# Attention scores from one projection per batch: queries and keys spread by role through a DRAM image, six rotating score banks

## The chip, the core and the metric

One core of a Trainium2 chip runs the whole program. The metric is the device time in microseconds of that core, median of several runs. The engines are TensorE (PE, with PEld for its weight loads), VectorE (DVE), ScalarE (ACT), GpSimd (POOL) and SyncE (SP), which here only issues DMAs. Each runs its own instructions in order and waits on semaphores.

## What is computed

A pre-norm block on x of shape (32, 256, 128), float32: 32 batches of 256 rows.

```python
x = x + attn(layernorm(x));  x = x + moe(layernorm(x))
# attn: 16 heads of 8 dims, scores / sqrt(8), causal
bias = slopes[:, None, None] * minimum(pos[None, :] - pos[:, None], 0)
attn = softmax(where(causal, Q @ K^T / sqrt(8) + bias, -inf));  out = (attn @ V) @ W_O.T
# moe: 8 experts, the best two of each row, their weights by a softmax of two logits
y += w_e * ((silu(xn @ W1a_e + b1a_e) * (xn @ W1b_e + b1b_e)) @ W2_e + b2_e)
```

## The kernel before

The program has two parts. The first does attention and routing, batch by batch, and scatters the normalised rows to their experts in DRAM. The second (from about 808 us of the profile on) runs 39 slots of 512 rows through their experts, and then mixes the two results of each row. Only the first part is changed.

**Scores.** A batch has four chunks c of four heads g. Head g of a chunk has 32 of the 128 partitions. One matmul makes the scores of several heads at once: the stationary operand is dense (all four heads of a chunk), the moving one is block-diagonal, so head g's columns hold zeros in the rows of the other heads. Each score tile is 128x512 and fills one PSUM bank. Scores are made twice: `scores_for_max` (dense queries `qs`, block-diagonal keys `km`) gives the row maxima, and `scores_for_exp` (dense keys `ks`, block-diagonal queries `qm`, with the maxima written into two of its rows) gives the transposed scores that ScalarE exponentiates. Each tile is a float32r matmul and a bf16 matmul that adds the causal mask (L811/L812, L815/L817, L828/L829, L832/L835).

**Roles.** To keep float32 precision in the float32r matmuls, each operand has its high part and its low part. Before, the projection weights `wq` and `wk` are widened by the host, so that a head's 32 partitions hold its 8 dims three times, and `project` (L799, after a bf16 matmul L798 with position rows) makes each chunk's 128 partitions from the inputs. ScalarE copies the bank rounded (`hi`, L460 for keys and L484 for queries), VectorE's `stack` (L539) subtracts it in the rows that are to hold the low part, VectorE's `masked_keys` (L547, four copies) spreads the keys into `km`, and GpSimd's `masked_queries` (L372, four copies) spreads the queries into `qm`. All this is done per half batch.

**Order.** A half batch is a step of `iteration(i, h, even)`, written out by hand per engine: h = 0 and 1 are the halves of batch i (two chunks each). In step (i, h) TensorE makes the scores for the maxima of batch i + 1 and the scores for the exponentials of batch i in turn, as groups u = 0, 1, 2 of two tiles; in between it projects, transposes the maxima (L907), weighs values (`weigh_values`, L845/L848: 0.79 us a call, two calls a half), transposes the weighted sums (L974) and the normalised outputs (`on`, L927), multiplies by W_O (L949) and transposes the next inputs (L981). On even batches h = 1 also transposes four row tiles (L856) and runs the router (L862); on odd batches h = 0 has twelve small picking steps on VectorE, and h = 1 counts rows. Loops over batches 6 to 27 hold two batches per turn; the rest is written out.

**Banks.** Of eight PSUM banks, `s1` has two (maxima) and `s2` two (exponentials), and X[0] to X[3] hold all else: X[0] weighted values, X[1] keys and transposed sums, X[2] queries and maxima, X[3] values, outputs, router. In group u a tile waits until the tile two before it in its own pair has been read (`max_ready` from VectorE, `exp_ready` from ScalarE). SP issues four small DMAs per half (L328), which put the maxima into `qm`.

Of the kernel before, what the change touches and what calls it, by code (L numbers as in the profile page):

```python
# [15 lines left out]
def build_program(nc, x_in, wq_in, wk_in, wv_in, wo_in, const_f32, const_bf16, ln_w_in, wg_in, bg_in, w1a_in, b1_in,  # L16
# [36 lines left out]
    with ctx:  # L53
# [8 lines left out]
        cf = sb("cf", [P, 3 + P], fp32)  # L62
        minus_half, lo_rows_q, lo_rows_k = cf[:, 0:1], cf[:, 1:2], cf[:, 2:3]
        ident = cf[:, 3:3 + P]
        mv_all = sb("mv_all", [P, TILES, 2], fp32)
        xs_dram = nc.dram_tensor("expert_inputs", [(E * REGION + EMPTY_TILES) * CHUNK, ROW], fp32, kind="Internal").ap()
        ys_dram = nc.dram_tensor("expert_outputs", [2 * TILES * P + (EMPTY_TILES + E) * CHUNK, D], fp32, kind="Internal").ap()
        w1 = sb("w1", [P, E, 2, F], fp32)
# [22 lines left out]
        with ExitStack() as part_a:  # L91
# [3 lines left out]
            wq = sba("wq", [P, NC, P], fp32)  # L95
            wk = sba("wk", [P, NC, P], fp32)
            wv = sba("wv", [P, D], fp32)
            wo = sba("wo", [P, D], fp32)
            cb = sba("cb", [P, P + 8 * P + S + 2 * NC * P], bf16)
# [3 lines left out]
            pos_rows = cb[:, 9 * P:9 * P + S]  # L103
            const_q = cb[:, 9 * P + S:9 * P + S + NC * P].rearrange("p (c m) -> p c m", c=NC)
            const_k = cb[:, 9 * P + S + NC * P:].rearrange("p (c m) -> p c m", c=NC)
# [7 lines left out]
            hi = sba("hi", [P, 2, 2, S], fp32r)  # L113
            qs = sba("qs", [P, NC, S], fp32r)
            ks = sba("ks", [P, 2, NC, S], fp32r)

            qm = [sba(f"qm{i}", [P, NC, NG, S], fp32r) for i in range(2)]
# [3 lines left out]
            parts = sba("parts", [P, NT, NG, 2, 2], fp32r)  # L121
            maxT = sba("maxT", [4 * NG, 2, S], fp32r)
            pk0 = sba("pk0", [P, 2, NG, S], fp32)
# [61 lines left out]
            s1 = part_a.enter_context(nc.psum_tensor("s1", [P, 2, 512], fp32))  # L185
            s2 = part_a.enter_context(nc.psum_tensor("s2", [P, 2, 512], fp32))


            X = [part_a.enter_context(nc.psum_tensor(f"x{i}", [P, 512], fp32)) for i in range(4)]


            x_loaded = sem("x_loaded")
            rest_loaded = sem("rest_loaded")
# [10 lines left out]
            km_ready = sem("km_ready")  # L204
            qm_ready = sem("qm_ready")
            v_ps = sem("v_ps")
            v_ready = sem("v_ready")
            hi_k = sem("hi_k")
            hi_q = sem("hi_q")
            proj_k = sem("proj_k")  # L210
            proj_q = sem("proj_q")
            stack_k = sem("stack_k")
# [1163 lines left out]
```

## Time and profile before

| | us |
|---|---|
| median of 3 runs | 1240.3 (1239.42 to 1240.45) |
| the profiled execution | 1238.6, of which its span is 1236.7 |
| first part: first input transposed on TensorE | 11.92 |
| first score tile, and first tile of step (0, 0) | 20.09 and 38.98 |
| end of step (31, 1) | 752.40 |
| first gather of the second part | 808.1 |

Read the two levels of the profile apart: shares of the whole span mix two parts with different limits. The first part's steady stretch is the one from about 100 to 740 us. In it, TensorE's start times tell more than its durations, since a matmul's record overlaps the next one's.

### The profile page before, as it was taken

Reading aid. Unit: us, or ns where it says so; the run is one execution under the profiler, and the core shown is the slowest. Engines: PE = TensorE matmul, PEld = TensorE weight load, DVE = VectorE, ACT = ScalarE, POOL = GpSimd, SP = SyncE. Lnnn points to the kernel's source line nnn. Section 1 sums busy time; section 2 is a strip of 40 time slices with the busy share of each in tenths; the row PEclk is TensorE's granted clock in tenths of the full one; section 3 lists DMA queues with packets and bytes.
Section 4 is the critical chain, followed back from the end, with each engine's and each line's share of the span. In section 5 each row is a group of like instructions: output and inputs, shape, how many; then the busy total and the mean of one; then the engine's idle time right before and its main releaser. Section 6 shows DMA issues by size and latency. Waiting matters only on the chain. (4 is left out here: it accounts for less than half of the span.)

```text
span 1236.7 us, 27399 instructions
## 1 busy us (share of the span) xinstructions
PE 1092.5 (88%) x7876; PEld 774.7 (63%) x7877; DVE 928.1 (75%) x2357; ACT 558.2 (45%) x1054; POOL 528.3 (43%) x724
## 2 busy tenths in 40 slices
PE   4899999999999999999999997169999999999940
PEld 2566655655655655655555654158888888888840
DVE  5888888989989989989889985346656565665628
ACT  1455544544544544544544543034444444444425
POOL 4223254454454454554554553504334433443330
PEclk9899999999999999999999998579999999999985
DMA  9100000000000000000000000241121112111129
GB/s 311 75 3 3 3 20 7 15 19 3 17 19 3 17 19 1 19 19 1 19 19 2 20 21 19 78 159 57 54 60 54 56 55 59 54 56 54 43 96 337
DMA packets 48888, 60.18 MB, mean 49 GB/s; under 512 B 7536, under 2 KB 37360, under 8 KB 48560
## 3 DMA queue, kind: packets, MB, share of 16 engines
q1 hardware_dynamic: 39760, 40.80, 10.5%
q0 software_dynamic: 9088, 18.89, 4.6%
q8 instruction: 20, 0.33, 0.1%
q14 instruction: 20, 0.16, 0.0%
HBM read 35.54 MB, written 27.12 MB: 51 GB/s over the span
## 5 line engine op out<-in xcount | busy, mean ns | idle before, releaser
L372 POOL TENSOR_SCALAR qm<-qs 32x512 fp32r<-32x512 f32 x256 | 160.7, 628 | 232.6 <-DVE qs L539 180.4
L1125 POOL DMA_INDIRECT expert_outputs<-ys,result_now x156 | 149.4, 958 | 246.3 <-DVE ys L1227 208.7
L562 DVE TENSOR_REDUCE negmax<-s 128x2 f32<-128x512 f32 (+1 forms) x384 | 245.2, 680 | 6.4 <-issue 2.9
L1262 PE MATMUL ab_ps<-xhl,w_now 128*128 128x512 f32 x936 | 236.1, 401 | 3.2 <-DVE w_now L1221 2.7
L1198 DVE SCALAR_TENSOR_TENSOR hT<-ab_ps,bias_now,sa 128x512 f32<-128x512 f32 x156 | 117.0, 750 | 105.3 <-ACT sa L1153 66.8
L1262 PEld LDWEIGHTS ab_ps<-xhl,w_now 128*128 128x128 f32 x936 | 171.4, 190 | 37.1 <-DVE w_now L1221 4.0
L1153 ACT ACTIVATE sa<-ab_ps,bias_now 128x512 f32<-128x512 f32 x156 | 107.6, 690 | 192.4 <-PE ab_ps L1262 189.2
L490 ACT ACTIVATE pk<-s 128x512 f32<-128x512 f32 x256 | 139.5, 599 | 42.3 <-PE s L835 42.2
L1283 PEld LDWEIGHTS y_psb<-w,hT 128*128 128x128 f32 x1248 | 145.2, 192 | 4.5 <-issue 1.4
L1283 PE MATMUL y_psb<-w,hT 128*128 x1248 | 145.7, 275 | 1.0 <-DVE hT L1198 1.0
L407 POOL DMA_INDIRECT expert_inputs<-xrows,slot_now x112 | 109.7, 980 | 45.8 <-issue 34.2
L547 DVE CAST km<-ks 32x512 fp32r<-32x512 f32 x256 | 117.3, 458 | 5.5 <-DVE slot_now L680 2.9
L832 PE MATMUL s<-qm,ks 128*128 128x512 f32 x256 | 116.3, 505 | 0.5 <-ACT pk L472 0.3
L815 PE MATMUL s<-km,qs 128*128 128x512 f32 x256 | 109.2, 485 | 0.6 <-DVE negmax L562 0.6
L456 ACT CAST maxT<-x 16x256 fp32r<-16x256 f32 x64 | 23.2, 362 | 175.1 <-PE x L907 175.1
L539 DVE SCALAR_TENSOR_TENSOR ks<-hi,cf,x 128x512 fp32r<-128x512 f32 x64 | 47.8, 747 | 46.7 <-ACT hi L460 46.7
L845 PE MATMUL x<-pk,va 128*32 128x256 f32 x1024 | 81.8, 391 | 0.0
L811 PE MATMUL s<-km,qs 128*128 128x512 f32 x128 | 63.5, 517 | 19.6 <-DVE negmax L562 17.0
L798 PE MATMUL x<-cb 128*128 128x256 bf16 x256 | 71.0, 277 | 8.3 <-issue 3.7
L799 PE MATMUL x<-xnT,wk 128*128 128x256 f32 x256 | 75.8, 392 | 0.0
L799 PE MATMUL x<-xnT,wq 128*128 128x256 f32 x256 | 74.0, 385 | 0.0
L817 PE MATMUL s<-cb 128*128 128x256 bf16 x256 | 72.7, 284 | 0.0
(146 smaller groups left out, 1923.7 us busy)
## 6 DMA issues: line engine op xcount, KB each, us to landing
xg<-expert_inputs SPq DMA_DIRECT2D x39, 264.0 KB, 2.8
yg<-expert_outputs SPq DMA_DIRECT2D x32, 256.0 KB, 4.1
w<-in_dram SPq DMA_DIRECT2D x3, 2048.0 KB, 14.3
qm<-maxT SPq DMA_DIRECT2D x256, 4.0 KB
out_dram<-xs SPq DMA_DIRECT2D x16, 256.0 KB, 4.1
xs<-in_dram SPq DMA_DIRECT2D x1, 3840.0 KB, 16.7
expert_outputs<-ys,result_now POOLq DMA_INDIRECT x156, 2.2
expert_inputs<-in_dram SPq DMA_DIRECT2D x8, 264.0 KB, 4.8
```

The source lines that it names most:

```text
L372: last = nc.gpsimd.tensor_scalar(qm[buf][32 * head:32 * head + 32, 2 * h:2 * h + 2, head, :], qs[32 * head:32 * head + 32, 2 * h:2 * h + 2 ...
L407: nc.gpsimd.indirect_dma_start(xs_dram, bass.IndirectOffsetOnAxis(slots[:, choice, t:t + 1], 0), rows[:, t, choice, :], None).then_inc(sca ...
L490: nc.scalar.activation(pk0[:, u - 1, 2 * b:2 * b + 2, :].rearrange("p h q -> p (h q)"), s2[:, b, :], ACT.Exp).then_inc(exp_ready, 1)
L547: last = nc.vector.tensor_copy(km[32 * head:32 * head + 32, 2 * p:2 * p + 2, head, :], ks[32 * head:32 * head + 32, par, 2 * p:2 * p + 2, :])
L562: reduce(dst, src, AX.X, ALU.max, negate=True).then_inc(max_ready, 1)
L799: last = nc.tensor.matmul(dst, w[:, ch, :], xnT[:, par, :], start=False, stop=True)
L815: nc.tensor.matmul(s1[:, b, :], qs[:, c, P:S], km[:, c, 2 * b:2 * b + 2, :], start=True, stop=False)
L832: nc.tensor.matmul(s2[:, b, :], ks[:, par, c, 0:P], qm[par][:, c, 2 * b:2 * b + 2, :], start=True, stop=False)
L1125: nc.gpsimd.indirect_dma_start(ys_dram, bass.IndirectOffsetOnAxis(result_now[:, 1 - s, t:t + 1], 0), ys[:, 1 - s, t, :], None).then_inc(y_ ...
L1198: stt(hT[:, s, c, :], ab_ps[c % 2][1][:, :], bias_now[:, s, FC + c:FC + c + 1], sa[:, c % 2, :], ALU.add, ALU.mult).then_inc(h_ready, 1)
L1262: last_i = nc.tensor.matmul(ab_ps[c % 2][ab][:, :], w1_now[:, s, wpart, ab, c * P:(c + 1) * P], xhl[:, s, xpart, :], start=m == 0, stop=m ...
L1283: last_i = nc.tensor.matmul(y_psb[o][:, t * D:(t + 1) * D], hT[:, o, c, t * P:(t + 1) * P], w2[:, bass.ds(e[0] * F + c * D, D)], start=c = ...
```

## The change

**Projection.** `wq` and `wk` are 128x128, columns ordered by dim, chunk and head. `project` makes both whole in one bank of X[1], once per batch, two matmuls, no position rows. ScalarE rounds it once (`hi`), VectorE subtracts once (`lo`, `low_parts`).

**Image.** SP writes `hi` and `lo` into a DRAM tensor `roles`, [2 parities][6 blocks][32 rows][1024], three DMAs per batch, and reads it back: `qd` and `kd`, dense, 96 rows of 4 KB each, and `km` and `qm`, block-diagonal, four DMAs of 24 rows x 2 x 1 KB per half and operand. Rows 96 to 127 of the four tiles hold constants (positions, ones), loaded once through another DRAM tensor at the start; rows 98 and 99 of `qm` get the maxima, now one DMA per half. `stack`, `masked_keys` and `masked_queries` are gone, and with them all of GpSimd's work of this kind. `qm` is one buffer, not two; `pk0` is doubled.

**Banks.** One tensor `sc` of six banks replaces `s1`, `s2` and two of X: group u of the maxima has banks (0,1), (4,5), (2,3), and of the exponentials (2,3), (0,1), (4,5). The mask matmul comes first in each tile and opens it. What used X[1] to X[3] shares X[0] and X[1].

**Steps.** One more step ahead (FIRST is -3); inputs are normalised and transposed a batch earlier; both `weigh_values` calls stand at the start of the next step. The expert weights, then `w1` in two DMAs ahead of the loop, now come one expert per batch from SP in the written-out steps, and the inputs in eight DMAs.

```diff
-                            sp.dma_start(qm[buf][row:row + 2, 2 * p:2 * p + 2, head, :].bitcast(fp32),
-                                         maxT[4 * head:4 * head + 4, p, :].bitcast(fp32)
+                def read_dense(buf, first_block, par, placed):
+                    sp.dma_start(buf[0:ROLES, par, :, :].rearrange("r c s -> r (c s)").bitcast(fp32),
+                                 image[par, first_block:first_block + 3, :, :].rearrange("b r x -> (b r) x")).then_inc(placed, 16)
+                def read_masked(buf, first_block, par, p, placed):
...
+                    for g in range(NG):
+                        sp.dma_start(buf[g:ROLES:NG, 2 * p:2 * p + 2, g, :].bitcast(fp32),
+                                     rows[g:ROLES:NG, 2 * p:2 * p + 2, :]).then_inc(placed, 16)
+                def write_roles(n, par):
...
+                    sp.wait_ge(hi_ready, n + 1)
...
+                    sp.dma_start(blocks(1, 3, 1), twice(0)).then_inc(image_written, 16)
+                    sp.dma_start(blocks(3, 5, 1), twice(1)).then_inc(image_written, 16)
+                    sp.wait_ge(lo_ready, n + 1)
+                    sp.dma_start(blocks(0, 6, 5), lo[:, :, :].bitcast(fp32)).then_inc(image_written, 16)
...
+                    if h == 0 and within(i + 1):
+                        sp.wait_ge(image_written, 48 * (i + 2))
+                        wait(sp, s1_ps, 12 * i + 12)
+                        read_masked(km, 3, 1 - par, 1, km_placed[1])
...
+                    if h == 1 and within(i + 2):
+                        sp.wait_ge(image_written, 48 * (i + 3))
+                        wait(sp, s1_ps, 12 * i + 18)
+                        read_masked(km, 3, par, 0, km_placed[0])
+                        read_dense(qd, 0, par, qd_placed)
...
-                    for c in range(2):
-                        ch = 2 * p + c
-                        dst = X[1 + q][:, c * S:(c + 1) * S]
-                        nc.tensor.matmul(dst, const[:, ch, :], pos_rows, start=True, stop=False)
-                        last = nc.tensor.matmul(dst, w[:, ch, :], xnT[:, par, :], start=False, stop=True)
-                    last.then_inc(proj_q if q else proj_k, 1)
+                    nc.tensor.matmul(X[1][:, 0:S], wq[:, :], xnT[:, par, :], start=True, stop=True)
+                    nc.tensor.matmul(X[1][:, S:2 * S], wk[:, :], xnT[:, par, :], start=True, stop=True).then_inc(proj_ps, 1)
...
+                pe.wait_ge(rows_set, 16 * 6)
...
+                def low_parts(n):
+                    dve.wait_ge(hi_ready, n + 1)
+                    wait(dve, image_written, 48 * n)
+                    tt(lo[:, :, :], X[1][:, :].rearrange("p (w s) -> p w s", w=2), hi[:, :, :].bitcast(fp32),
+                       ALU.subtract).then_inc(lo_ready, 1)
```

**How it moves the instructions.** TensorE, middle of step (even i, 0), in the loop. Before, the keys' projection, with the first tile of the group for the exponentials behind it:

```order
L798 MATMUL x1<-cb 128x256 [waits xnT_ready]
L799 MATMUL x1<-xnT,wk 128x256
L798 MATMUL x1<-cb 128x256
L799 MATMUL x1<-xnT,wk 128x256
L822 ISA
L89 ISA [waits max_placed0]
L828 MATMUL s2<-qm0,ks 128x512 [waits exp_ready]
L829 MATMUL s2<-cb 128x512
```

After:

```order
L821 MATMUL sc<-cb 128x2x128 [waits exp_ready] x2
L850 MATMUL sc<-km,qd 128x512 x2
L812 MATMUL x1<-xnT,wq 128x256 [waits xnT_ready,oT_ready]
L813 MATMUL x1<-xnT,wk 128x256
L837 ISA
L821 MATMUL sc<-cb 128x2x128 [waits max_ready]
L837 REGISTER_ALU
L821 MATMUL sc<-cb 128x2x128 [waits max_ready]
L850 MATMUL sc<-qm,kd 128x512 x2
```

The projection of a half's keys (and likewise of its queries, a group later) is replaced by one of both per batch, and a pair of tiles now has its two masks first and then its two score matmuls.

TensorE, end of the same step. Before:

```order
L845 MATMUL x0<-pk0,va 32x256 [waits oT_ready,exp_ready]
L845 MATMUL x0<-pk0,va 32x256 x3
L848 MATMUL x0<-pk1,va 32x128 x4
L89 REGISTER_ALU [waits oT_ready]
L974 MATMUL x1<-cf,oT 128x128 [waits on_ready,stack_k]
L974 MATMUL x1<-cf,oT 128x128 x3
L977 REGISTER_ALU
L981 MATMUL x3<-cf,xn 128x128 [waits x1_ready,xn_ready]
```

After:

```order
L980 MATMUL x0<-wo,onT 128x128
...
L1013 MATMUL x0<-cf,oT 128x128 [waits oT_ready,x1_ready]
L1013 MATMUL x0<-cf,oT 128x128 x3
L855 REGISTER_ALU [waits v_ready,lo_ready]
L860 MATMUL x1<-pk0,va 32x256 [waits oT_ready,exp_ready]
L860 MATMUL x1<-pk0,va 32x256 x3
L863 MATMUL x1<-pk1,va 32x128 x4
```

The transposes of the sums (`oT`) now wait for `x1_ready`, VectorE's addition of this step's output, because they share the bank X[0] with it; and the first weighing waits right behind them for the last exponentials, with no tile work in between.

SP, one turn's first half of the loop. Before:

```order
L328 DMA qm0<-maxT 2x2x256 [waits maxT_ready,qm_ready]
L328 DMA qm0<-maxT 2x2x256 x3
L324 REGISTER_ALU
L328 DMA qm1<-maxT 2x2x256 [waits maxT_ready,qm_ready]
L328 DMA qm1<-maxT 2x2x256 x3
```

After (step (i, 0), and the head of step (i, 1)):

```order
L348 DMA km<-roles 24x2x256 [waits s1_ps]
L348 DMA km<-roles 24x2x256 x3
L348 DMA qm<-roles 24x2x256 [waits s2_ps]
L348 DMA qm<-roles 24x2x256 x3
L341 DMA kd<-roles 96x1024
...
L406 DMA qm<-maxT 2x8x256 [waits s2_ps]
...
L368 DMA roles<-hi 128x2x256 [waits km_placed0,qm_placed0,km_placed1,qm_placed1]
L369 DMA roles<-hi 128x2x256
L372 DMA roles<-lo 128x2x256 [waits lo_ready]
```

SP goes from 8 DMAs per batch to 23: 13 in a step with h = 0 (8 masked reads, `kd`, the maxima, three writes) and 10 in one with h = 1 (8 masked reads, `qd`, the maxima).

## Rows read from the trace of the kernel before

**Rows 1.** The page: clock TensorE was granted, in 40 slices; SP's DMA queue (packets, MB, share).

```profile
PEclk9899999999999999999999998579999999999985
q1 hardware_dynamic: 39760, 40.80, 10.5%
```

**Rows 2.** Busy time by stretch: each engine's us (instructions), granted clock, DMA share, GB/s.

```profile
300.00:400.00 100.00, 94.83 (x752) 58.38 (x750) 88.77 (x249) 48.72 (x101) 50.79 (x80) 1.00 0.04 12
740.00:800.00 60.00, 28.60 (x252) 19.37 (x251) 30.52 (x136) 13.53 (x28) 30.88 (x41) 0.71 0.10 31
```

**Rows 3.** Timeline of TensorE: starts of three batches (start us, us, engine, line, operation).

```profile
305.62 0.64 PE L845 MATMUL x<-pk,va 128*32 128x256 f32 x8
...
328.99 0.64 PE L845 MATMUL x<-pk,va 128*32 128x256 f32 x8
...
352.24 0.64 PE L845 MATMUL x<-pk,va 128*32 128x256 f32 x8
```

**Rows 4.** Timeline of TensorE inside step (even, 0): tiles, projection, transposed sums.

```profile
310.08 0.48 PE L815 MATMUL s<-km,qs 128*128 128x512 f32 x1
...
310.44 0.48 PE L815 MATMUL s<-km,qs 128*128 128x512 f32 x1
...
310.88 0.27 PE L798 MATMUL x<-cb 128*128 128x256 bf16 x1
310.99 0.60 PE L799 MATMUL x<-xnT,wq 128*128 128x256 f32 x2
311.43 0.27 PE L798 MATMUL x<-cb 128*128 128x256 bf16 x1
...
315.45 0.66 PE L974 MATMUL x<-cf,oT 128*128 128x128 f32 x4
316.01 0.41 PE L981 MATMUL x<-cf,xn 128*128 128x128 f32 x2
```

**Rows 5.** The same view: first and last of TensorE's six idle times there.

```profile
317.55 0.50 PE L811 MATMUL s<-km,qs 128*128 128x512 f32 x1 [0.34 <-DVE negmax L562]
...
348.82 0.68 PE L888 MATMUL x<-wv,xnT 128*128 128x128 f32 x4 [0.32 <-DVEq L676]
```

**Rows 6.** Groups up to 700 us: busy us, mean ns of one, idle before.

```profile
L547 DVE CAST km<-ks 32x512 fp32r<-32x512 f32 x241 | 110.0, 457 | 5.1 <-DVE slot_now L680 2.7
L539 DVE SCALAR_TENSOR_TENSOR ks<-hi,cf,x 128x512 fp32r<-128x512 f32 x61 | 45.6, 747 | 45.2 <-ACT hi L460 45.2
```

**Rows 7.** Timeline of ScalarE: two exponentials, then the copy of the transposed outputs.

```profile
310.26 1.10 ACT L472 ACTIVATE pk<-s 128x512 f32<-128x512 f32 x2
311.22 0.40 ACT L476 COPY onT<-x 128x256 f32<-128x256 f32 x1
```

**Rows 8.** Timeline of VectorE: addition of the output, two reductions, four scaled row tiles.

```profile
315.45 0.42 DVE L589 TENSOR_TENSOR xs<-x,xs 128x256 f32 x1
...
316.84 1.26 DVE L562 TENSOR_REDUCE negmax<-s 128x2 f32<-128x512 f32 x2
...
323.98 2.09 DVE L621 TENSOR_SCALAR xrows<-xs,mv_all,scale 128x128 f32 x4
```

**Rows 9.** SP's DMA issues by line: duration ns min/median/max, first and last start.

```profile
L328 SPq DMA_DIRECT2D qm<-maxT x208: 608/609/626, 103.3 to 694.6; - x104
L1099 SPq DMA_DIRECT2D yg<-expert_outputs x32: 332/333/432, 1198.2 to 1227.6; - x32
```

**Rows 10.** DMA issues: KB each, median us from issue to landing.

```profile
xs<-in_dram SPq DMA_DIRECT2D x1, 256.0 KB, 2.9
out_dram<-xs SPq DMA_DIRECT2D x16, 256.0 KB, 4.1
```

**Rows 11.** Timeline of TensorE: first score tile, steps (0, 0) and (32, 0).

```profile
20.09 0.47 PE L811 MATMUL s<-km,qs 128*128 128x512 f32 x1 [2.58 <-DVE qs L539]
...
38.98 0.77 PE L811 MATMUL s<-km,qs 128*128 128x512 f32 x1 [2.46 <-DVE negmax L562]
...
752.40 0.64 PE L845 MATMUL x<-pk,va 128*32 128x256 f32 x8
```

More of the change, by code:

```diff
@@ L251, in schedule @@
                         iteration(i + 1, h, even=False)
[L252 removed]
+                for i in range(NB - 6, LAST):
                     step(i)
@@ new lines, in mask, with masks_for_max @@
+                def mask(bank, pattern, u, half):
+                    if u == 0:
+                        nc.tensor.matmul(bank, ident_bf, pattern, start=True, stop=False, skip_group_check=True)
+                    else:
+                        diag = bank.rearrange("p (c k) -> p c k", c=2)[:, :, half * P:half * P + P]
+                        nc.tensor.matmul(diag, ident_bf, pattern[:, 0:2 * P], start=True, stop=False, skip_group_check=True)
+                def masks_for_max(i, h, u):
+                    before, freed = ((exp_ready, 6 * (2 * i + h - 1) + 3), (exp_ready, 6 * (2 * i + h - 1) + 5),
+                                     (exp_ready, 6 * (2 * i + h) + 1))[u]
+                    for b in range(2):
+                        wait(pe, before, freed + b)
+                        if isinstance(i, int):
+                            wait(pe, max_ready, 6 * (2 * i + h + 1) + 2 * u + 1 + b)
+                        mask(bank1(u, b), causal, u, 1)
@@ new lines, in masks_for_exp, with scores @@
+                def masks_for_exp(i, h, u):
+                    freed = (6 * (2 * i + h + 1) + 5, 6 * (2 * i + h + 2) + 1, 6 * (2 * i + h + 2) + 3)[u]
+                    for b in range(2):
+                        pe.wait_ge(max_ready, cap(freed + b, 6 * HALVES))
+                        if isinstance(i, int):
+                            wait(pe, exp_ready, 6 * (2 * i + h - 1) + 2 * u + 1 + b)
+                        mask(bank2(u, b), causalT, u, 0)
+                def scores(bank_of, dense, masked, par, p, u, done):
+                    for b in range(2):
+                        block = slice(0, P) if (u == 0) == (dense is qd) else slice(P, S)
@@ L948, in iteration @@
                         for t in range(NT):
-                            last = nc.tensor.matmul(X[3][:, S + t * D:S + (t + 1) * D], onT[:, t * P:(t + 1) * P], wo[:, :],
+                            last = nc.tensor.matmul(X[0][:, S + t * D:S + (t + 1) * D], onT[:, t * P:(t + 1) * P], wo[:, :],
                                                     start=True, stop=True)
                         last.then_inc(y_ps, 1)
-                    if h == 1 and not even:
-                        values(i, par, even)
@@ L1339, in layout_constants, with by_dim @@
                    + TILES * q[:, None, None]).astype(np.uint32)
-    return f32, b16, route, route16, empty.view(np.float32), result_rows
-def wide(w, np):
-    out = np.zeros((128, 4, 4, 32), w.dtype)
-    wt = w.T.reshape(128, 4, 4, 8)
-    for copy in range(3):
-        out[:, :, :, 4 + 8 * copy:12 + 8 * copy] = wt
-    return out.reshape(128, 4, 128)
+    return f32, b16, rows, route, route16, empty.view(np.float32), result_rows
+def by_dim(w):
+    return w.T.reshape(128, 4, 4, 8).transpose(0, 3, 2, 1).reshape(128, 128)
 def kernel(L0_attn_x, L0_attn_W_Q, L0_attn_W_K, L0_attn_W_V, L0_attn_W_O, L0_ffn_ln_w, L0_ffn_Wg, L0_ffn_bg, L0_ffn_W1a,
```

597 lines of the change are left out of this document (289 added, 308 removed).

## The prediction

> **What bounds the kernel now.** The two parts must be read apart, so I went first to the busy times by stretch. From 300 to 400 us TensorE is busy 94.8 of 100 us at the full clock (1.00, its 2.4 GHz level), VectorE 88.8, ScalarE 48.7, GpSimd 50.8, and the DMA engines 4% [rows 2]. TensorE sets the pace of the first part with VectorE close behind. The second part is not touched by the change and I leave it as it is.
>
> How much is work and how much waiting? TensorE's timeline says it: four steps, that is two batches, take 352.24 - 305.62 = 46.62 us, 23.31 a batch (23.37 and 23.25) [rows 3]. Six idle times of 0.28 us or more stand between them, 2.1 us in all; the first is 0.34, the last 0.32 us, and four of the six end on VectorE [rows 5]. So TensorE has few gaps, and most come from a VectorE that is nearly full.
>
> **What goes from TensorE.** Read starts, not durations. A 256-column piece of a projection takes 311.43 - 310.88 = 0.55 us from start to start, of which the position rows take 310.99 - 310.88 = 0.11 and the float32 matmul 0.44 [rows 4]. A batch has 8 such pieces, 4.40 us. The new projection has two float32 matmuls of 256 columns, 0.88 us. That saves 3.52 us a batch, 7.04 in four steps: 46.62 - 7.04 = 39.6 us, if all waits stay. The score tiles keep their two matmuls each, 310.44 - 310.08 = 0.36 us a tile [rows 4]; I cost the new order of masks and scores at nothing, since the array streams the same columns (if the weight load no longer hides behind a mask, 0.05 us for each of 48 tiles in four steps would be 2.4 us; I keep that for the range).
>
> **What goes from the others.** VectorE loses eight copies of 457 ns and four subtractions of 747 ns a batch, 6.64 us [rows 6], and gains one subtraction, about 0.75: its 20.7 us a batch (88.8% of 23.3) become some 14.8. ScalarE loses three of four rounding copies. GpSimd loses its 0.6 us copies. None of these is the bound, so they are worth only the TensorE idle that they end: at most the 2.1 us above, giving 39.6 - 2.1 = 37.5 us.
>
> **What the change adds on TensorE's path.** Eight banks are shared out anew. The six score banks make every tile wait for a reader three groups back, not two, and I see no wait there. But all else now sits in two banks, and the order shows new waits. I stepped through one turn of the loop with durations from the rows:
> - In both steps with h = 0, the output matmul waits for ScalarE's `onT`. Behind the scores of group 1, ScalarE has two exponentials (1.10 us) and the copy (0.40) [rows 7], about 1.45 us with one exponential starting early; TensorE has 0.14 + 0.72 us of transposes and tiles meanwhile. Wait 0.6 us, twice: 1.2.
> - At the end of these steps the transposed sums wait for `x1_ready`. From the last maxima tile VectorE has two reductions (1.26), the split of the maxima (0.4) and the addition (0.42) [rows 8], 2.1 us with hand-overs; TensorE has the wait above, the output matmul and two tiles, 1.7. Wait 0.4 on even batches; on odd ones three picking steps more, of 0.2 us each, make it 1.0: together 1.4.
> - In the even batch's h = 1 step the row transposes wait for VectorE's scaled rows: reductions 1.26 and rows 2.09 [rows 8], about 3.2 us from the same tiles against 2.0 us of TensorE work. Wait 1.2; less if the 2.09 shrinks without GpSimd beside it.
> - The values wait for ScalarE's `maxT` in the h = 1 steps: 0.15 each, 0.3.
> - Each step now opens with a weighing that needs the last exponentials. Two of them take 1.1 us [rows 7]; TensorE has only the transposes of the sums, 316.01 - 315.45 = 0.56 us [rows 4]. Where those did not wait themselves, 0.5 us: 0.7 in four steps.
>
> Together 4.8 us: 37.5 + 4.8 = 42.3. Adding waits that partly overlap says too much; stepping through with every start carried along gave 40.2. I take the middle, 41.2 us in four steps, 20.6 a batch: 2.7 us less. Steps (0, 0) to (31, 1) run from 38.98 to 752.40 us [rows 11], 32 batches: 86.7 us saved.
>
> **Is the image hidden?** A batch moves 0.75 MB into DRAM and 1.5 MB out. The queue's packets are about 1 KB, 39760 in 10.5% of 16 engines' span, so 52 ns each [rows 1]; 2300 KB are 2300 x 52 ns / 16 = 7.5 us of all engines, in 20.6. The round trip: the low part is ready about 7 us into step (i, 0). SP writes, landing 2.9 to 4.1 us later [rows 10]; then it reads `km` and `qd` (five issues at most 0.61 us each [rows 9], 3.1 us, landing 3 us later): 7 + 4.1 + 3.1 + 3 = 17.2 us. They are needed at 21.5, in step (i + 1, 0). Behind them SP has four reads of `qm` and the DMA of the maxima, issued by 7 + 4.1 + 6.1 = 17.2 and landed by about 20; needed at 23. So it is hidden with 3 to 4 us in hand, and that cover is SP's own issue time.
>
> **The start.** TensorE now waits for the constant rows, which go DRAM to DRAM (1.3 MB), are waited for, and come back in six DMAs (1.5 MB). At 0.3 MB/us behind 1.1 MB of other loads they land at about 20 us, where today the first score tile starts (20.09) [rows 11]. Then projection, `hi`, `lo` and a first round trip of 8 to 10 us: first score about 34. Step (-1, 1) needs a second round trip. Part of this overlaps with what today is a slow ramp from 20.09 to 38.98 us, so I put step (0, 0) at 51: plus 12 us (bounds 6 and 20; nothing hides it, as TensorE has no other work).
>
> **Sum.** 1238.6 (the profiled execution) - 86.7 + 12 = 1163.9. The median before is 1.7 us above that execution: **1165 us**. Own range: a period of 39.6 / 2 = 19.8 gives -112 + 8, 1136; 42.3 / 2 = 21.15 gives -69 + 16, 1187.
>
> **Rivals.**
> *The waits are not there* (1105). VectorE and ScalarE have so much room that nothing but today's work counts: 37.5 / 2 = 18.75 us, 4.56 x 32 = 146 less, plus 12. For it: VectorE idle a quarter of the time. Against: each wait above follows from an in-order queue, not from load. Chance 0.15.
>
> *SP or the round trip paces the batch* (1210). 23 issues a batch instead of 8. At 0.61 us they are 14.0 us; SP also sits through the landing of the writes (4.1) and one wait for the maxima (1), 19.1 in all, below 20.6 by little. An issue is 0.33 us for a plain tile and 0.61 for the small pattern of the maxima [rows 9], and the masked reads (24 rows, four partitions apart) are nearer to the latter. From 0.67 us an issue SP paces; at 0.73 the batch takes 22 us: -42 + 12. Chance 0.22.
> The Trainium skill (DMA: Bandwidth & Descriptors, section Bandwidth) speaks against the 48 KB reads: transfers under 64 KB are dominated by descriptors, 0.95 us for 64 KB, and one should batch to 1 MiB. By its table, as an estimate, 16 such reads one after another take 15 us and the rest of the 2.3 MB some 9, 24 us a batch, and the kernel would be slower. The packets of rows 1 overlap on 16 engines, which is why I count 7.5.
>
> *Slower than before* (1295). The same mechanism further on: with 17 patterned issues at 1.0 us, 6 plain ones at 0.43, and 5.1 of waits, a batch takes 24.7 us: +1.4 x 32 + 12. It decides from 22.9 us a batch, an issue of 0.77 us, where the saving no longer pays for the start. TensorE idle between steps would then also fall to its 1.2 GHz level at times, as from 740 to 800 us, where it is busy under half and the clock is 0.71 [rows 2]. Chance 0.13.
>
> *It does nothing measurable*, by a chance meeting of these: 0.02. My forecast: 0.48.
>
> **How the numbers follow.** The range holds my own case, most of the second rival up to a period of 22.5 us, and the first rival's nearer part: 1110 to 1225. Left out: the slower case (0.13) and the fast end (0.07). Faster by over 0.2% (about what a measurement of this kernel can tell from no change, 2.5 us): 0.48 + 0.15 + 0.22 - 0.01 = 0.84; slower 0.13; same 0.03.
>
> **What would show it.** Right: four steps of 40 to 42 us on TensorE; its idle times before the transposed sums (after VectorE's addition), the output matmul (after `onT`) and the row transposes; no idle before score tiles after a DMA; step (0, 0) near 51 us; clock 1.00 in the loop. Wrong: tiles that wait for `km`, `qm` or the maxima (SP's issues above 0.67 us, or landings above 5); steps under 38 us (waits overestimated); a first score tile outside 28 to 42 us; pairs of tiles over 0.80 us from start to start (weight loads uncovered).

## The result and the profile after

| | before | after |
|---|---|---|
| time, median of 4 runs each | 1240.38 us | 1221.39 us (1220.25 to 1223.06) |
| ratio, 95% interval | | 0.985 [0.983, 0.987] |
| span of the profiled execution | 1236.7 us | 1219.7 us |
| first score tile | 20.09 us | 38.20 us |
| step (0, 0) | 38.98 us | 54.20 us |
| a batch in the loop | 23.3 us | 21.3 us |

19.0 us less, where 75 were forecast. The sign holds, and the range of 1110 to 1225 by its last 4 us; the gain is a quarter of what I said. The spans differ by 17.0 us, and the pieces are: step (0, 0) starts 15.2 us later (12 forecast); the 32 batches from there to step (32, 0) take 734.12 - 54.20 = 679.9 us in place of 713.4, so 33.5 less (86.7 forecast); from there to the first gather of the second part 2.7 us more; the second part 1.4 less.

The page of the changed kernel, against [rows 1]:

```profile
PE 972.8 (80%) x7172; PEld 709.8 (58%) x7237; DVE 731.2 (60%) x2005; ACT 507.4 (42%) x958; POOL 356.4 (29%) x467
PEclk9698999999999999999999997589999999999985
q1 hardware_dynamic: 104032, 118.49, 31.7%
```

Its windows, in the columns of [rows 2]:

```profile
100.00:200.00 100.00, 81.95 (x626) 51.16 (x635) 59.07 (x173) 42.73 (x89) 14.62 (x27) 0.94 0.51 161
300.00:400.00 100.00, 83.95 (x711) 52.58 (x712) 67.91 (x221) 44.21 (x92) 25.14 (x38) 1.00 0.41 126
```

In the loop TensorE falls from 94.83% busy to 83.95 and VectorE from 88.77 to 67.91, at the same full clock. So no engine that computes is the bound; the work went and a wait came. The DMA engines are at 0.41, which speaks against their bandwidth; the first run below tests it. The image and the constant rows add (0.317 x 1219.7 - 0.105 x 1236.7) / 32 = 8.0 us of all sixteen a batch, where I had 7.5.

TensorE's timeline, one batch of the changed kernel, its waits only:

```profile
301.53 0.73 PE L850 MATMUL sc<-km,qd 128*128 128x512 f32 x2 [0.47 <-DMA qd<-roles]
304.69 0.70 PE L850 MATMUL sc<-qm,kd 128*128 128x512 f32 x2 [1.10 <-DMA qm<-maxT]
309.16 0.71 PE L980 MATMUL x<-wo,onT 128*128 128x128 f32 x4 [0.42 <-ACT onT L529]
311.72 0.66 PE L1013 MATMUL x<-cf,oT 128*128 128x128 f32 x4 [1.16 <-DVE xs L610]
321.08 0.64 PE L860 MATMUL x<-pk,va 128*32 128x256 f32 x8 [0.50 <-ACT pk L500]
```

The lower three are the waits that the prediction had stepped through. The upper two are those that it named as the sign that it was wrong: score tiles that wait for a DMA. Who is late is seen on SP's queue in the same batch (start, duration, count of issues):

```profile
303.29 3.21 SPq L348 DMA_DIRECT2D km<-roles  x4
306.61 3.17 SPq L348 DMA_DIRECT2D qm<-roles  x4
309.82 0.50 SPq L341 DMA_DIRECT2D kd<-roles  x1
310.69 0.67 SPq L406 DMA_DIRECT2D qm<-maxT  x1
312.04 0.38 SPq L368 DMA_DIRECT2D roles<-hi  x1
312.47 0.46 SPq L369 DMA_DIRECT2D roles<-hi  x1
313.05 0.43 SPq L372 DMA_DIRECT2D roles<-lo  x1
315.78 3.23 SPq L348 DMA_DIRECT2D km<-roles  x4
319.05 0.50 SPq L341 DMA_DIRECT2D qd<-roles  x1
319.73 3.19 SPq L348 DMA_DIRECT2D qm<-roles  x4
323.28 0.66 SPq L406 DMA_DIRECT2D qm<-maxT  x1
```

The next batch begins at 324.59: 21.30 us. Four masked reads take 3.2 us, 0.80 each, and so 16 of them 12.8; the other seven issues 3.6. With the small gaps between them (0.6 us in all) SP issues for about 17.0 us. The rest, 4.3 us, it sits through: 2.3 from 313.48 to 315.78, until the write of `lo` has landed, and about 2 in four shorter waits, before the DMAs of the maxima, before the writes of `hi` and before the next batch's reads of `km`. SP goes round without room, and 21.3 us is the batch.

The opening, VectorE and TensorE:

```profile
7.02 0.23 DVE L710 TENSOR_SCALAR wq<-wq 128x128 f32<-128x128 f32 x1 [1.11 <-DMA cb<-in_dram]
21.99 0.23 DVE L712 TENSOR_SCALAR wg<-wg,ln_w 128x8 f32<-128x8 f32 x1 [14.74 <-DMA bg<-in_dram]
...
22.95 0.66 PE L996 MATMUL x<-cf,xn 128*128 128x128 f32 x2 [22.95 <-DVE xn L562]
38.20 1.19 PE L850 MATMUL sc<-km,qd 128*128 128x512 f32 x2 [10.81 <-DMA qd<-roles]
54.20 1.19 PE L850 MATMUL sc<-km,qd 128*128 128x512 f32 x2 [5.87 <-DMA qd<-roles]
```

VectorE waits 14.74 us for `bg`, the last of six small loads of the router, which SP now issues behind its wait for the copy of the constant rows and behind the reads of these rows. Then come two round trips, 15.3 and 16.0 us from start to start. How long the copy takes to land differs from execution to execution where no edit touches it: 6.3 us in the run `e1_pool_qm`, 6.9 here, 9.4 in `e6_loads_off_sp`, and the first transpose follows it (22.45 us in the first, 22.95 here). So a shift of the opening by up to 2.5 us in one profile isn't yet an effect of an edit.

### The profile page after: what moved, and what is told of

It reads as the page before. It is cut to its first block and busy times, and to the rows that moved or that the text cites. A ratio compares the mean times of both kernels' runs of the same rounds, so it can differ in the third digit from the quotient of the medians.

```text
span 1219.7 us, 26018 instructions
## 1 busy us (share of the span) xinstructions
PE 972.8 (80%) x7172; PEld 709.8 (58%) x7237; DVE 731.2 (60%) x2005; ACT 507.4 (42%) x958; POOL 356.4 (29%) x467
## 5 line engine op out<-in xcount | busy, mean ns | idle before, releaser
L584 DVE TENSOR_REDUCE negmax<-sc 128x2 f32<-128x512 f32 (+1 forms) x384 | 247.0, 685 | 197.2 <-PE sc L850 189.9
L500 ACT ACTIVATE pk<-sc 128x512 f32<-128x512 f32 x384 | 208.8, 598 | 94.6 <-PE sc L850 89.6
L850 PE MATMUL sc<-km,qd 128*128 128x512 f32 x384 | 144.5, 458 | 43.2 <-DMA qd<-roles 43.2
L850 PE MATMUL sc<-qm,kd 128*128 128x512 f32 x384 | 141.4, 450 | 25.5 <-DMA qm<-maxT 24.2
L463 POOL DMA_INDIRECT expert_inputs<-xrows,slot_now x112 | 109.1, 974 | 39.8 <-issue 39.8
L850 PEld LDWEIGHTS sc<-km,qd 128*128 128x128 f32 x384 | 62.4, 196 | 65.2 <-issue 38.8
L821 PE MATMUL sc<-cb 128*128 128x256 bf16 x512 | 99.1, 276 | 0.0
L850 PEld LDWEIGHTS sc<-qm,kd 128*128 128x128 f32 x384 | 61.2, 194 | 48.0 <-issue 41.6
L818 PE MATMUL sc<-cb 128*128 128x512 bf16 x192 | 65.7, 398 | 10.3 <-issue 9.9
L821 PEld LDWEIGHTS sc<-cb 128*128 128x128 bf16 x512 | 47.3, 99 | 19.6 <-issue 11.2
L1013 PE MATMUL x<-cf,oT 128*128 128x128 f32 x256 | 41.3, 284 | 18.1 <-DVE xs L610 17.9
```

What stands on the lines that cost most here:

```text
L463: nc.gpsimd.indirect_dma_start(xs_dram, bass.IndirectOffsetOnAxis(slots[:, choice, t:t + 1], 0), rows[:, t, choice, :], None).then_inc(sca ...
L500: nc.scalar.activation(out.rearrange("p g q -> p (g q)"), bank2(u, b), ACT.Exp).then_inc(exp_ready, 1)
L584: reduce(dst, src, AX.X, ALU.max, negate=True).then_inc(max_ready, 1)
L818: nc.tensor.matmul(bank, ident_bf, pattern, start=True, stop=False, skip_group_check=True)
L821: nc.tensor.matmul(diag, ident_bf, pattern[:, 0:2 * P], start=True, stop=False, skip_group_check=True)
L850: nc.tensor.matmul(bank_of(u, b), dense[:, par, 2 * p + (b if u == 0 else u - 1), block], moving, start=False, stop=True, skip_group_check ...
```

## Experiments

**The theory** after the result: SP's in-order queue of issues paces the batch, since a masked read costs 0.80 us and not the 0.61 I had allowed. Its rivals: the round trip of bytes is late (landing, bandwidth), or the waits among TensorE, VectorE and ScalarE are longer than stepped through. "Relieved kernel" is the first run's.

**Take issues off SP.** GpSimd, 29% busy, issues the eight masked reads of `qm`; bytes and pieces stay.

```diff
-                        read_masked(qm, 0, par, 1, qm_placed[1])
...
+                    for g in range(NG):
+                        nc.gpsimd.dma_start(qm[g:ROLES:NG, 2 * p:2 * p + 2, g, :].bitcast(fp32),
+                                            rows[g:ROLES:NG, 2 * p:2 * p + 2, :]).then_inc(placed, 16)
...
+                        pool.wait_ge(image_written, 48 * (i + 1))
...
+                        wait(pool, s2_ps, 12 * i)
...
+                        read_queries(par, 1, qm_placed[1])
```

> The changed kernel, with the masked reads of qm (8 of SP's 23 issues a batch) issued by GpSimd instead. Theory 1, SP's queue paces the batch (16.9 us of issues and 4.3 us that it sits through, of 21.3): SP keeps 10.6 us of issues, the pace passes to the hand-overs between TensorE, VectorE and ScalarE, 20.2 to 20.6 us a batch, and the first six batches lose their extra 2 us: 1180 to 1192 us. Theory 2, the round trip through DRAM or the DMA engines' load paces: the same bytes move on the same trip, 1217 to 1226. Theory 3, the hand-overs already pace: 1217 to 1226, and the maxima's DMA is not what TensorE waits for.

Measured 1159.39 us, 0.935 [0.934, 0.937]: 62 us below the changed kernel, with the same bytes. Starts of the projection, and waits, of the relieved kernel:

```profile
290.03 0.59 PE L830 MATMUL x<-xnT,wq 128*128 128x256 f32 x2
330.15 0.59 PE L830 MATMUL x<-xnT,wq 128*128 128x256 f32 x2
...
313.84 0.71 PE L998 MATMUL x<-wo,onT 128*128 128x128 f32 x4 [0.42 <-ACT onT L547]
316.39 0.66 PE L1031 MATMUL x<-cf,oT 128*128 128x128 f32 x4 [1.16 <-DVE xs L628]
325.75 0.64 PE L878 MATMUL x<-pk,va 128*32 128x256 f32 x8 [0.49 <-ACT pk L518]
```

Four steps take 40.1 us here (39.8 on average from 231 to 609 us), and no tile of them waits for a DMA. The bytes were never late; SP was. Bandwidth isn't the bound in the early batches either: they run fastest while the DMA engines are busiest (window, then busy us by engine, clock, DMA share):

```profile
100.00:200.00 100.00, 92.02 (x766) 58.00 (x770) 69.99 (x219) 49.03 (x102) 44.28 (x76) 1.00 0.58 179
```

The time is some 20 us below what the theory expected. The eight batches from the second projection fall from 22.4 to 18.9 us, where it had counted 2 us for six of them, and the loop's 19.9 us are less than its 20.2 to 20.6. GpSimd issues four such reads faster:

```profile
305.09 2.44 POOL L469 DMA_DIRECT2D qm<-roles  x4 [1.20 <-PE sc L868]
315.85 2.35 POOL L469 DMA_DIRECT2D qm<-roles  x4 [8.33 <-PE sc L868]
```

**Take nearly all masked reads away**, on the changed kernel (the loop over g runs once, so that three of four heads are missing from `km` and `qm`):

```diff
-                    for g in range(NG):
+                    for g in range(1):
                         sp.dma_start(buf[g:ROLES:NG, 2 * p:2 * p + 2, g, :].bitcast(fp32),
```

> The changed kernel with only one of the four masked reads of each group (4 instead of 16 a batch): three quarters of km and qm are not refreshed, so that part of the computation is left out. Theory 1: SP is left with 11 issues a batch, 7.4 us, and the pace is that of the hand-overs, as in e1: 1178 to 1190. Theory 2, round trip or DMA load: a third of the read bytes go, and the trip is shorter by three issues, about 2.4 us a batch if it paces: 1140 to 1160. Theory 3: 1217 to 1226.

Measured 1146.72 us, 0.925 [0.923, 0.927]; 19.7 us a batch, no wait for a DMA from 300 to 600 us. The time is below the first theory's range and inside that of the second, so by its number alone this run speaks for the trip or the bytes; it takes away issues and bytes together and can't tell them apart. The first run can, since there all bytes still move, and it comes within 0.2 us a batch of this one. So 19.7 us is what TensorE and its exchanges with the other engines need in this order of work.

**Add issues, not bytes**: each masked read of `km` in two, one per chunk.

```diff
+                        for g in range(NG):
+                            for c in range(2 * p, 2 * p + 2):
+                                sp.dma_start(buf[g:ROLES:NG, c:c + 1, g, :].bitcast(fp32),
```

> The changed kernel with each masked read of km split into two of half the size: 8 more issues a batch, the same bytes. Theory 1: 8 x 0.65 to 0.80 us more on SP in every batch, 5.2 to 6.4 us, 32 batches: 1385 to 1425 us. Theory 2, DMA load: the same bytes, at most 20 us more. Theory 3: SP's slack takes it, 1221 to 1240.

Measured 1395.16 us, 1.126 [1.124, 1.128], slower than the kernel before. SP's queue, with eight issues where four stood:

```profile
311.97 5.99 SPq L350 DMA_DIRECT2D km<-roles  x8
318.08 3.22 SPq L354 DMA_DIRECT2D qm<-roles  x4
```

0.75 us each, at half the bytes, so an issue's price hardly hangs on its size; a batch takes 27.1 us, 5.8 more for 8 issues (6.0 us). So an issue added to SP lies on the path with nearly its whole length. TensorE waits up to 5.3 us for a DMA in this loop, and its granted clock is 0.89 from 400 to 600 us.

**What makes an issue long?** On the relieved kernel SP makes eight more reads a batch into a spare tile, each shape at a line of its own. In short form, not the code's own lines:

```
+ (1) L358  spare[1:ROLES:NG, 0:2, 0, :] <- rows[1:ROLES:NG, 0:2, :]   24 rows, strided to strided, 2 x 1 KB
+ (2) L359  spare[24:48, 2:4, 0, :]      <- rows[1:ROLES:NG, 0:2, :]   target side by side
+ (3) L360  spare[48:72, 2:4, 0, :]      <- rows[24:48, 0:2, :]        both side by side
+ (4) L361  spare[72:96, 2, :, :]        <- one piece of 2 KB a row    both side by side
+ (5) L364  spare[2:ROLES:NG, 0, :, :]   <- one piece of 2 KB a row    target strided
+ (6) L366  spare[3:ROLES:NG, 0, 0, :]   <- rows[1:ROLES:NG, 0, :]     both strided, 1 KB
+ (7) L367  spare[0:ROLES, 4, 0, :]      <- rows[:, 0, :]              96 rows, 1 KB
+ (8) L368  spare[0:1, 4, 1, :]          <- rows[0:1, 0, :]            one row
```

> Built on the kernel whose query reads GpSimd issues (1159.4 us), with nothing left out of the computation. SP issues eight more reads a batch into a spare tile, each shape at a place of its own, so that its issue can be read singly: (1) 24 rows four partitions apart, two pieces of 1 KB, as the masked reads have them; (2) the same source rows to 24 partitions side by side; (3) source and target side by side, two pieces; (4) the same as one piece of 2 KB a row; (5) one piece of 2 KB a row to partitions four apart; (6) partitions four apart at both ends, one piece of 1 KB; (7) 96 rows, one piece of 1 KB; (8) one row, one piece. Theory A, the partition stride of the target makes an issue 0.76 to 0.80 us: (1), (5), (6) are so, the others 0.33 to 0.50. Theory B, the stride of the source rows: (1), (2), (6). Theory C, the count of pieces (48, 48, 48, 24, 24, 24, 96, 1) sets it: (7) the longest, (8) the shortest. Theory D, it is a fixed price of a pattern of three dimensions, or of an issue as such. With as many issues on SP as the changed kernel has, the time goes back towards it, 1195 to 1225 us, by the theory that the queue paces; 1158 to 1165 us by a theory in which the landing of the query reads had been late and not SP's queue.

Its queue of SP:

```profile
309.05 0.51 SPq L343 DMA_DIRECT2D qd<-roles  x1
309.78 0.77 SPq L364 DMA_DIRECT2D spare<-roles  x1
310.59 0.71 SPq L366 DMA_DIRECT2D spare<-roles  x1
311.36 0.50 SPq L367 DMA_DIRECT2D spare<-roles  x1
311.91 0.28 SPq L368 DMA_DIRECT2D spare<-roles  x1
...
318.07 0.79 SPq L358 DMA_DIRECT2D spare<-roles  x1
318.91 0.53 SPq L359 DMA_DIRECT2D spare<-roles  x1
319.48 0.36 SPq L360 DMA_DIRECT2D spare<-roles  x1
319.88 0.37 SPq L361 DMA_DIRECT2D spare<-roles  x1
```

The partition stride of the target adds most (0.79 against 0.53 with strided source rows, 0.77 against 0.37 without), the stride of the source rows 0.17 (0.53 against 0.36). One piece or two a row is nothing (0.37, 0.36), and 96 rows cost 0.50 whether a row is 1 KB or, as for `qd`, 4 KB, less than 24 strided ones; neither pieces nor a fixed price explain it. So theory A holds in the main, B in part. If a head's rows lay side by side in image and tile, 16 reads would by this estimate issue in about 16 x 0.36 = 5.8 us, not 12.8; as a whole kernel that wasn't tried. The time, 1200.47 us, 0.968 [0.966, 0.970], went back by 41 us for 4.3 us of issues a batch, as the theory of the queue expected. The first eight batches go from 18.9 to 21.5 us and the loop from 19.9 to 20.7, and tiles wait for `qd` again, up to 3.0 us. The eight reads also move 0.36 MB more a batch (the DMA engines 0.49 busy from 400 to 600 us, 0.42 without them), so this return in time is weaker evidence than the split reads, which added no bytes.

**Loads off SP.** The changed kernel, with the loads of expert weights and of x that SP made between the batches issued by GpSimd (`sp.dma_start` becomes `nc.gpsimd.dma_start` in `load_more`). They are 25, not the 23 of the expectation: 7 for x, 16 for the experts, 2 more.

> Built on the changed kernel (1221.4 us). The loads of expert weights and of the rest of x, 23 issues that SP makes between the batches of the first eleven steps, are issued by GpSimd instead; everything else is left. Theory A, SP's queue of issues paces the changed kernel: the early batches fall from 23.1 us to the 21.2 us of the loop, and the time falls by 8 to 16 us, to 1205 to 1213 us. Theory B, the loads slow the early batches by their bytes or the early batches have another cause: 1219 to 1224 us.

Measured 1215.22 us, 0.981 [0.979, 0.982]: 6.2 less, not the 8 at least that were expected. The eight batches from the second projection take 213.2 - 43.0 = 170.2 us, before 219.6 - 40.5 = 179.1, so 1.1 us less each; but the opening was 2.5 us later in this execution, by its copy of the constant rows (9.4 us to land, not 6.9), and the loop 0.1 us a batch longer. The direction fits SP's queue, the size lies between the two theories.

**The exchange over `x1_ready`.** On the relieved kernel VectorE adds the output before it splits the maxima.

```diff
                         maxima(g, 2)
-                        pick(8)
-                        split_maxima(g)
...
                     if h == 0 and within(i - 2):
                         add_attention(i)
+                    pick(8)
+                    if within(i + 1):
+                        split_maxima(g)
...
```

> Built on the kernel whose query reads GpSimd issues (1159.4 us; 40.1 us for two batches, in which TensorE waits 1.16 and 0.17 us for VectorE's addition to xs). VectorE makes that addition ahead of the split of the maxima and leaves the statistics where they are. Theory A, with SP relieved the exchanges between TensorE and VectorE set the pace: 0.5 to 1.2 us less for two batches, 1140 to 1152 us. Theory B, TensorE's own rate sets it, or the split, now 0.5 us later, is late in its place: within 3 us of 1159 us. Theory C, the split becomes the later one by more than the addition gained: 1163 to 1170 us.

Measured 1155.26 us, 0.931 [0.929, 0.933]: 4.1 less, between A and B. Its TensorE:

```profile
313.70 0.71 PE L1002 MATMUL x<-wo,onT 128*128 128x128 f32 x4 [0.41 <-ACT onT L547]
315.60 0.66 PE L1035 MATMUL x<-cf,oT 128*128 128x128 f32 x4 [0.51 <-DVE xs L628]
...
324.97 0.64 PE L882 MATMUL x<-pk,va 128*32 128x256 f32 x8 [0.49 <-ACT pk L518]
```

The wait falls from 1.16 to 0.51 us, but the one for the last exponentials now shows in the other batch too (0.33 us at 295.48). Two batches take 39.3 us there (290.11 to 329.38), against 40.1, and the loop's average is 19.55 against 19.89 us a batch; the eight batches from the second projection gain only 0.5 us together.

**Six banks or pairs?** On the relieved kernel each group of tiles waits also for the reader of the group before it of its own kind.

```diff
+                        wait(pe, max_ready, 6 * (2 * i + h + 2) + 2 * u - 1 + b)
+                        wait(pe, exp_ready, 6 * (2 * i + h) + 2 * u - 1 + b)
```

> Built on the kernel whose query reads GpSimd issues (1159.4 us). Each group of score tiles waits in addition until the group before it of its own kind has been read, as when the maxima and the exponentials have a pair of banks each. Theory A, the six rotating banks are what ended the idle times of the kernel before, 2.1 us in two batches: they come back, 1 us a batch, 1180 to 1195 us. Theory B, the other edits (shorter VectorE work) ended them and the rotation is worth nothing by itself: 1157 to 1164 us.

Measured 1171.35 us, 0.943 [0.941, 0.945]: 12 more, between A and B. The profile puts little of it in the loop: projections from 299.1 to 641.9 us, against 290.0 to 631.6 without the waits, are 1.2 us longer over 17 batches; 6.6 us were lost in the first 15. Another 2.5 us lie in the opening, where the copy of the constant rows took 8.8 us to land and not 6.3, which isn't the edit's doing. So the rotation is worth almost nothing in the loop: without it the idle times of [rows 5] don't come back, which leaves the shorter VectorE work as their likely end. What it is worth in the first 15 batches, and through which wait, was not followed.

**The opening**, three tries. First the copy of the constant rows issued before all other loads, on the changed kernel (`sp.dma_start(rows_dram, const_rows)` moved up to the first place):

> The changed kernel with the copy of the constant rows issued ahead of all other loads, not behind seven of them. The chain at the start is constants, first projection, first round trip: the copy is done some 4 us earlier and the first score tile starts at 34 instead of 38.2 us: 1216 to 1219 us. If the start is bound by the second round of loads behind it (weights for the router, which VectorE waits for) instead: no change.

Measured 1223.29 us, 0.987 [0.985, 0.988]: nothing. The reads of the constants are issued at 7.25, not 10.96 us, and `bg` at 12.41, not 16.04; it still lands at 22, 9.7 us after its issue and not 5.9. So the router's loads are late by the bytes ahead of them, and not by SP's wait alone. Then fewer bytes, on the relieved kernel:

```diff
-                sp.dma_start(km[ROLES:P, :, :, :] ...  rows_dram[:, 2 * NC * S:(2 + NG) * NC * S])
+                sp.dma_start(km[ROLES:ROLES + 2, :, :, :] ...  rows_dram[0:2, 2 * NC * S:(2 + NG) * NC * S])
-                sp.dma_start(qm[ROLES:P, :, :, :] ...  rows_dram[:, (2 + NG) * NC * S:])
+                sp.dma_start(qm[ROLES + 4:ROLES + 12, :, :, :] ...  rows_dram[4:12, (2 + NG) * NC * S:])
```

> Built on the kernel whose query reads GpSimd issues (1159.4 us). The constant rows of the two masked buffers are read as the 2 and 8 rows that are not zero, in place of 32 each: 0.16 MB in place of 1.05 MB. Theory A, the opening 22 us wait for the bytes of these reads, which landed 5.5 and 7.3 us after their issue: the first score starts 3 to 5 us earlier and the time is 1154 to 1157 us. Theory B, the opening waits for a chain of round trips whose length has nothing to do with these bytes: under 1 us changes, 1158 to 1161 us.

Measured 1159.74 us (1157.48 to 1165.58), 0.934 [0.933, 0.936]: B by the time, but the trace says less than that. `bg` lands 4.3 us after its issue, not 6, as fewer bytes are ahead of it; the whole copy, which this edit leaves, took 8.8 us to land in this execution and not 6.3. A gain of 2 us could hide in this spread. By itself neither the order of the copy nor the size of the reads brought a gain that can be seen. Then the place of the router's loads, on the kernel with the addition first. All six go ahead of the copy, and TensorE's wait for the constant rows goes from ahead of everything to its first score tile:

```diff
+                sp.dma_start(rc[:, :], route_f32).then_inc(wb_loaded, 16)
...
                 sp.dma_start(rows_dram, const_rows).then_inc(rows_copied, 16)
                 sp.wait_ge(rows_copied, 16)
...
-                pe.wait_ge(rows_set, 16 * 6)
...
+                                    pe.wait_ge(rows_set, 16 * 6)
```

> Built on the kernel with the query reads on GpSimd and the addition ahead of the split (1155.3 us, first transposes at 24.8, first score at 40.4 us). The six loads for the router are issued ahead of the copy of the constant rows, for whose landing SP waits 8 us, and TensorE waits for the constant rows at its first score, not at its first transpose. Theory A, the opening lost its time behind that wait of SP: VectorE, which needs the last of these loads, starts about 10 us earlier, the first score comes 7 to 11 us earlier, 1144 to 1149 us. Theory B, the constant rows (1.3 MB copied, 1.5 MB read) have to be there by the first score and end no earlier than 22 us, so that only 3 to 6 us come of it: 1149 to 1153 us. Theory C, the opening waits for bytes and the order of the loads is nothing: within 2 us of 1155 us.

Measured 1150.65 us, 0.928 [0.926, 0.929]: 4.6 less than 1155.26, which is B. Its TensorE and SP:

```profile
10.37 0.66 PE L1018 MATMUL x<-cf,xn 128*128 128x128 f32 x2 [10.37 <-DVE xn L579]
33.64 1.19 PE L870 MATMUL sc<-km,qd 128*128 128x512 f32 x2 [18.79 <-DMA qd<-roles]
```

```profile
17.93 0.39 SPq L371 DMA_DIRECT2D roles<-lo  x1
18.36 0.48 SPq L298 DMA_DIRECT2D xs<-in_dram  x1
26.33 3.39 SPq L347 DMA_DIRECT2D km<-roles  x4
```

The first transposes come 14.4 us earlier than in the kernel with the addition first, the first score only 6.8, of which 2.2 are the copy's (8.5 us to land there, 6.3 here): SP's issue of the last image write ends at 18.32, and it reads on at 26.33, 8.0 us later, behind the constants (2.3 us in the loop). If their bytes matter now, the two edits go together, the copy cut too:

> As the run before it, with the constant rows of the masked buffers copied and read as the 2 and 8 rows that are not zero. If the bytes of the constants hold up the first score once the loads are ahead of them, this one is 2 to 5 us below the run before it; if not, within 2 us of it.

Measured 1147.32 us, 0.925 [0.923, 0.926], 3.3 less, so they do: the best whole version, 74 us below the changed kernel. First score 30.48 us, step (0, 0) 46.30 against 54.20.

**All on GpSimd.** Query reads, loads, small constants and the addition first in one kernel:

> The query reads issued by GpSimd, with all three further edits of this job: the small constant reads, the loads issued by GpSimd, the addition ahead of the split. If their gains add up, 1159.4 less 4 for the constants, less 0 to 5 for the loads (SP has room already), less 7 to 19 for the addition: 1131 to 1149 us. If the loads on GpSimd delay its query reads, the early batches show waits on them and the time is 1150 us or more.

Measured 1158.22 us, 0.935 [0.933, 0.936]: the second case by its time, but not by the wait that it named, as no tile waits for a masked query read from 60 to 600 us. Its TensorE between 176 and 200 us:

```profile
187.63 0.66 PE L899 MATMUL x<-cf,xrows 128*128 128x128 f32 x4 [2.81 <-DVE xrows L668]
```

GpSimd sends row tiles between 169.6 and 183.4 us, two weight loads (1.18) and four query reads (2.37) amid them; VectorE can't overwrite the tiles in time, and this batch takes 25.6 us. GpSimd's queue, too, has a length.

## Why the prediction missed

**What bounds TensorE, and what goes from it: right.** Projection pieces (0.43 us each from start to start) and idle went as forecast. The relieved kernel's four steps took 40.1 us, 39.8 on average; stepping through with starts carried along gave 40.2, the middle I took 41.2.

**The new waits: right in place, somewhat too large in sum**, as long as SP isn't in the way. In the relieved kernel's two batches the transposes of the sums wait 0.17 and 1.16 us for VectorE (0.4 and 1.0 forecast), the output product 0.42 for `onT` (0.6), the weighing 0.49 for the exponentials (0.7), the row transposes 0.6 for the scaled rows (1.2), the values 0.2: 3.4 us together, where I had 4.8.

**"Is the image hidden?": this is the step that failed.** It said five issues "at most 0.61 us each" and a cover of 3 to 4 us. Measured are 0.80 from start to start for a masked read. Sixteen of them make 12.8 us where I had 9.8; the other seven at 3.6 were overpriced by 0.7. With 0.6 of gaps, which I had at nothing, and the waits SP sits through, 4.3 (I had 5.1), its round takes 21.3 us, not 19.1. The cover I counted was for one trip's latency; the queue's length per batch, which I worked out only in the rival, had to be held against the batch of my own forecast, 20.6, and 0.67 us an issue was enough to break it. The nearest row was the short pattern of `maxT`, 0.61 [rows 9], whose target is two partitions; I took the nearest row as an upper end, though nothing in it bounded a wider stride. Of the rival "SP or the round trip paces" with 0.22 it was SP that happened: it gave 22 us a batch and 1210, measured are 21.3 and 1221.

**Terms sized wrongly beside it.** All 32 batches at one saving of 2.7 us. In the loop it was 2.0. The eight batches from 40.5 to 219.6 us took 22.4 each in the changed kernel. The kernel before was quicker in its early batches than in its loop (104.63 to 124.97 and 147.22 us, for instance, 20.3 and 22.3 a batch) and took 21.5 each for the eight from 46.01 to 217.88. So nothing was saved there, and 0.9 us a batch was lost. That is the larger part of what 33.5 lacks to 32 x 2.0 = 64. SP issues 21 loads more in that stretch; taking them off SP gave back 1.1 us a batch, taking the masked query reads off it 3.5. TensorE's clock fell beside the waits, which the forecast had only for its slower rival:

```profile
60.00:100.00 40.00, 30.05 (x230) 18.27 (x231) 18.84 (x44) 16.87 (x34) 1.77 (x4) 0.93 0.48 152
```

It is 0.94 from 100 to 200 us, where the kernel before and the relieved one have 1.00 in both stretches.

**A near hit that is partly luck.** The relieved kernel lands 6 us under my 1165. Its 32 batches took 19.3 us on average where I had 20.6, but those of the kernel before took 22.3, not 23.3; its start was 15.4 us later, where I had 12. The errors nearly cancel.

**The start: plus 15.2, not plus 12.** Constants were forecast at 20 and landed at 20.5 (issued at 13.21, 7.3 us to land); the first score was forecast at 34 and came at 38.20. The order of the queue failed there: I had SP's wait for the copy in front of the constants, not the router's loads behind it and VectorE waiting for the last of them until 21.99. The first round trip takes 11.0 us from SP's first write at 27.20 to the score, not 8 to 10, and 15.3 with the transposes and the projection ahead of it.

**The size of the reads.** In the changed kernel's loop the DMA engines are 0.41 busy. The relieved kernel moves the same reads at 19.9 us a batch with the engines 0.43 busy, and its query reads land 2.2 us after their issue (median) while GpSimd issues one every 0.6 us:

```profile
qm<-roles POOLq DMA_DIRECT2D x256, 48.0 KB, 2.2
```

So several are in flight together. The Trainium skill (DMA: Bandwidth & Descriptors, section Bandwidth) calls transfers under 64 KB dominated by descriptors and advises batches of 1 MiB; its figures, taken one after another, made the estimate of 24 us a batch and a slower kernel. The traces don't agree with that sum, since the transfers overlap. Its advice of fewer and larger ones points the way that the runs do, as eight more issues of half the size cost 5.8 us a batch; fewer and larger reads weren't tried.

**The slower rival** (1295) needed an issue of 0.77 us. Issues came to 0.80, yet the kernel was not slower, because that price held for 16 of 23 issues and the others and the waits were cheaper; splitting reads showed the same mechanism further on, at 27.1 us and 1395.

## What to carry to other kernels

When a change turns copies into DMAs, add up what each issuing queue spends per turn, issues and the waits that it sits through in order, and hold it against the turn that you hope for; a sum close under it is no cover (here 19.1 us, as I had it, against 20.6), and the price per issue has to be known for the pattern at hand. Then spread issues over engines that have room, but not so that they meet other work due there. At a program's start, put small loads that everyone waits for ahead of any wait and of any large transfer in the same queue.

## What the runs showed of the hardware

- SP's issue of a small DMA depends on its pattern and hardly on its size: 0.28 us for one row, 0.36 for 24 rows side by side, 0.50 for 96 rows, 0.53 with strided source rows, 0.71 to 0.79 with a target four partitions apart.
- The same pattern issued by GpSimd takes 0.59 to 0.61 us (2.35 and 2.44 for four), against 0.80 on SP. The Trainium skill (DMA: Bandwidth & Descriptors, section SWDGE vs HWDGE vs iDMA) describes SP's path as having the faster setup; for this pattern the issuing engine's own time is the other way round, and how soon the first byte moves on either path no run here shows.
- SP waits 2.3 us in the loop from the end of its issue of the last image write (256 KB) until the image has landed, and 8.0 us at the start behind the constants' reads (`e11_loads_first`).
- A copy of 1.3 MB from DRAM to DRAM at the start landed 6.3 to 9.4 us after its issue in executions whose edits don't touch it.
- TensorE kept the full clock of 2.4 GHz (1.00 granted) in the changed kernel's loop at 84% busy with waits of at most 1.2 us (300 to 600 us), and had 0.94 between 100 and 200 us at 82%, with waits of up to 3.4 us for `qd`. In the loop of the split reads, with waits of up to 5.3 us, it had 0.89.
